# Hybrid attention and feed-forward kernel on eight cores: token layout, load order and place of the own-token gather changed

**Profile.** The page is one execution under the profiler, slowest core; times in us unless marked ns, Lnnn a source line. Parts: engine busy times, 40 slices in busy tenths (PEclk is TensorE's granted clock), DMA queues, the critical chain, the costliest instruction groups (busy, mean ns, idle before and its releaser), DMA issues.

```text
span 253.9 us, 6568 instructions; the slowest of 8 cores (249.0 to 253.9 us)
## 1 busy us (share of the span) xinstructions
PE 233.6 (92%) x2527; PEld 155.3 (61%) x2527; DVE 168.8 (66%) x444; ACT 135.2 (53%) x224; POOL 79.8 (31%) x105
## 2 busy tenths in 40 slices
PE   1999969999999999899879888999999999999995
PEld 1797548888749586545436554665555555566554
DVE  3741330378936799787798999979989978532223
ACT  4585220012485573853445554566776676757762
POOL 4003000000006074796998632363122221212210
PEclk9999997999999999999999999999999999999999
DMA  6999981000000271831732720300000000000002
GB/s 167 267 262 293 267 289 76 17 4 0 3 1 0 68 193 52 223 88 37 188 92 68 194 58 22 89 3 3 3 3 3 0 3 3 4 0 4 3 0 83
DMA packets 21136, 19.87 MB, mean 78 GB/s; under 512 B 8050, under 2 KB 20082, under 8 KB 20978
## 3 DMA queue, kind: packets, MB, share of 16 engines
q1 hardware_dynamic: 21070, 19.45, 27.7%
q10 hardware_dynamic: 36, 0.00, 0.0%
HBM read 10.37 MB, written 0.52 MB: 43 GB/s over the span
## 4 chain that ended last, share of the span: by engine, by line
PE 53%; DVE 20%; SPq 10%; DMA 8%; ACT 5%; issue 3%; DVEq 0%; ACTq 0%
PE ps L969 12%; PE ps L1109 11%; PE ps L1052 10%; PE ps L1125 9%; DVE pm L803 7%; DMA region_k<-in_wq_a 6%; SPq L323 4%; PE ps L1186 3%; DVE region_p L768 3%; PE ps L948 2%; DVE ps L800 2%; PE ps L1025 2%; DVE region_p L780 1%; PE ps L1031 1%; DVE region_p L776 1%
## 5 line engine op out<-in xcount | busy, mean ns | idle before, releaser
L665 ACT ACTIVATE region_p<-ps 128x1024 f32<-128x1024 f32 (+3 forms) x96 | 69.1, 772 | 41.4 <-PE ps L1109 41.4
L803 DVE TENSOR_REDUCE pm<-ps 128x1 f32<-128x512 f32 (+2 forms) x116 | 71.1, 649 | 9.4 <-PE ps L1052 7.0
L1052 PE MATMUL ps<-region_k,qst 96*32 96x512 bf16 (+3 forms) x640 | 49.0, 353 | 6.3 <-DVE pm L803 3.4
L465 POOL TENSOR_TENSOR region_p<-region_p,seen 128x128 int32<-128x128 int32 x64 | 28.5, 455 | 74.7 <-ACT region_p L665 74.6
L1109 PE MATMUL ps<-qst,region_k 98*128 98x256 bf16 (+7 forms) x384 | 38.5, 242 | 0.9 <-ACT region_p L665 0.4
L1125 PE MATMUL ps<-region_p,vu 128*17 128x256 f32 (+7 forms) x768 | 38.3, 317 | 0.0
L1109 PEld LDWEIGHTS ps<-qst,region_k 98*128 98x128 bf16 x384 | 29.3, 97 | 13.2 <-ACT region_p L665 5.3
L1052 PEld LDWEIGHTS ps<-region_k,qst 96*32 96x32 bf16 x640 | 13.9, 94 | 25.7 <-DVE pm L803 12.3
L1125 PEld LDWEIGHTS ps<-region_p,vu 128*17 128x17 f32 x768 | 19.9, 97 | 15.5 <-issue 1.8
L800 DVE CUSTOM_DVE_ANT_0 ps<-ps,masks 128x128 f32<-128x128 f32 (+3 forms) x44 | 21.5, 495 | 3.6 <-PE ps L1052 3.1
L418 POOL TENSOR_TENSOR region_p<-region_p,region_r 128x1024 f32<-128x1024 f32 x4 | 9.5, 2366 | 41.7 <-ACT region_p L530 41.7
(11 more groups left out here) (133 smaller groups left out, 290.8 us busy)
## 6 DMA issues: line engine op xcount, KB each, us to landing
region_k<-hml SPq DMA_DIRECT2D x24, 256.0 KB, 3.2
region_r<-in_rope SPq DMA_DIRECT2D x1, 2048.0 KB, 19.7
x<-in_x SPq DMA_DIRECT2D x3, 512.0 KB, 8.5
qst<-hml SPq DMA_DIRECT2D x24, 64.0 KB, 2.8
region_k<-in_wvT_a SPq DMA_DIRECT2D x1, 1024.0 KB, 14.1
region_k<-in_wkT_a SPq DMA_DIRECT2D x1, 1024.0 KB, 15.2
region_k<-in_woT_a SPq DMA_DIRECT2D x1, 1024.0 KB, 17.7
region_k<-in_wq_a SPq DMA_DIRECT2D x4, 256.0 KB, 11.4
```

The source lines that it names most:

```text
L465: pool.tensor_tensor(tile, tile, seen[:, :].unsqueeze(1).to_broadcast([P, HG, OT]), ALU.mult).then_inc(hid_ok, 1)
L665: act.activation(prob[:, s % SLOTS_P, :, off:], ps[:, bank:bank + 2, :].rearrange("p b (h t) -> p (b h) t", t=QB)[:, :, off:], ACT.Exp, sc ...
L803: dve.tensor_reduce(to, bank[:, 0:keys], AX.X, ALU.max).then_inc(mx_done, 1)
L1052: last = pe.matmul(ps[h * COLS:(h + 1) * COLS, bank, 0:keys], qst[0:KROWS, u * HG + h, (j * GT + a) * OT:(j * GT + a + 1) * OT], kst[0:KRO ...
```

**Starting point.**

| what | before |
|---|---|
| times of three runs | 253.63, 274.86, 275.01 us (median 274.86) |
| profiled execution, span of its slowest core (core 3) | 253.9 us |
| spans of the eight cores | 249.0 to 253.9 us |
| PE (TensorE) busy | 233.6 us (92%) |
| DVE (VectorE) busy | 168.8 us (66%) |
| ACT (ScalarE) busy | 135.2 us (53%) |
| POOL (GpSimd) busy | 79.8 us (31%) |
| DMA | 19.87 MB in 21136 packets, 20082 of them under 2 KB |
| chain of waits, by engine | PE 53%, DVE 20%, SPq 10%, DMA 8%, ACT 5% |

**Computes.**

```python
x = x + attn_a(layernorm(x), W_q, W_k, W_v, W_o)      # linear attention: kv = k^T v, no softmax, 16 heads of 64
x = x + ffn(layernorm(x), weight, disha)              # x @ weight.T + pooled(x) @ disha
x = x + attn_b(layernorm(x), wq, wk, wv, wo, biases)  # 16 heads of 16, rotary, causal softmax
x = x + ffn(layernorm(x), weight, disha)

def ffn(x, weight, disha):       # disha: 64 x 256
    result = einsum('bsd,od->bso', x, weight)
    pooled = x.reshape(..., 4, 64).sum(axis=-2)
    return result + pooled @ disha
# x: 2 sequences x 2048 tokens x 256, float32
```

**Change tried.** The loads of x put four consecutive tokens of each group of 512 into one partition, so that a partition's part of a group is one stretch of 4 KB; the copy that follows the third transposition puts the tokens back into the old order, and the gather of the own tokens becomes 16 transfers in place of 4. The loads of the feed-forward weight and of disha are issued behind those of W_q, disha with 128 rows in place of 256. The product that gives the column mean (`mean_w`, `w_sum`) and its subtraction follow the matrix product with W_q. SyncE issues the gather of the own tokens ahead of group 2's stacking, with waits for x, for the rotary cosines of groups 0 and 1 and for the sines of group 0.

```diff
--- before.py
+++ after.py
@@ -217,7 +217,7 @@
     u_sb = chain_part(PAIRS * D).rearrange("p (r d) -> p r d", d=D)
     kvT = chain_part(PAIRS * DKA).rearrange("p (r d) -> p r d", d=DKA)
     g_sb = chain_part(KC * D).rearrange("p (c d) -> p c d", c=KC)
-    dsh = chain_part(KC * D).rearrange("p (c d) -> p c d", c=KC)
+    dsh = chain_part(D)
     xn1 = chain_part(2 * GT * D).rearrange("p (s t d) -> p s t d", s=2, t=GT)
 
 
@@ -306,21 +306,21 @@
 
     @block.sync
     def _(sp):
-        x_dram = io["x"].rearrange("(t p) d -> p t d", p=P)
+        x_dram = io["x"].rearrange("(g p j) d -> p g j d", p=P, j=GT)
         for j in range(2):
-            sp.dma_start(x[:, j, :], x_dram[:, j, :]).then_inc(x_first[j], 16)
-        sp.dma_start(x[:, 2:GT, :], x_dram[:, 2:GT, :]).then_inc(x_in[0], 16)
+            sp.dma_start(x[:, j:j + 1, :], x_dram[:, 0, j:j + 1, :]).then_inc(x_first[j], 16)
+        sp.dma_start(x[:, 2:GT, :], x_dram[:, 0, 2:GT, :]).then_inc(x_in[0], 16)
         for g in range(1, GROUPS):
-            sp.dma_start(x[:, g * GT:(g + 1) * GT, :], x_dram[:, g * GT:(g + 1) * GT, :]).then_inc(x_in[g], 16)
+            sp.dma_start(x[:, g * GT:(g + 1) * GT, :], x_dram[:, g, :, :]).then_inc(x_in[g], 16)
         sp.dma_start(wvT_a, io["wvT_a"].rearrange("(c p) n -> p c n", p=P)).then_inc(wv_in, 16)
         sp.dma_start(wkT_a, io["wkT_a"].rearrange("(c p) n -> p c n", p=P)).then_inc(wk_in, 16)
-        sp.dma_start(weff[:, :, :], io["ffn_wT"].rearrange("(c p) n -> p c n", p=P)).then_inc(ffn_in, 16)
-        sp.dma_start(dsh, io["disha"].rearrange("(c p) n -> p c n", p=P)).then_inc(ffn_in, 16)
         sp.dma_start(woT_a, io["woT_a"].rearrange("(c p) n -> p c n", p=P)).then_inc(wo_in, 16)
         wq_heads = io["wq_a"].rearrange("(i k q) n -> k q i n", k=4, q=DKA)
         for i, heads in enumerate(((0, 2), (3, 1))):
             for half, head in enumerate(heads):
                 sp.dma_start(wq_a[half * DKA:(half + 1) * DKA, 4 * i:4 * i + 4, :], wq_heads[head]).then_inc(wq_in, 16)
+        sp.dma_start(weff[:, :, :], io["ffn_wT"].rearrange("(c p) n -> p c n", p=P)).then_inc(ffn_in, 16)
+        sp.dma_start(dsh, io["disha"][0:P, :]).then_inc(ffn_in, 16)
         sp.dma_start(wqkvo[:, :, :, :], io["wqkvo"].rearrange("(c p) i n -> p c i n", p=P)).then_inc(layer_in, 16)
         sp.dma_start(biases[:, :, :], io["biases"]).then_inc(layer_in, 16)
         sp.dma_start(rope, io["rope"]).then_inc(rope_in, 16)
@@ -341,9 +341,23 @@
                              m_row[:, n, h * OT:(h + 1) * OT]).then_inc(m_in, 16)
 
 
+        def own_tokens():
+
+            sp.wait_ge(x2_ok, TILES)
+            sp.wait_ge(cos_ok, 4)
+            sp.wait_ge(sin_ok, 2)
+            sp.dma_start(wo_bias, io["bo_b"].partition_broadcast(P)).then_inc(own_in, 16)
+            by_rank = x[:, :, :].rearrange("p (g j) d -> p j g d", j=GT)
+            for a in range(GT):
+                for j in range(GT):
+                    sp.dma_start(xo[a * OT + j:(a + 1) * OT:GT, :, :],
+                                 by_rank[a * OT:a * OT + OT // GT, j, :, :]).then_inc(own_in, 16)
+
         rows_before = {(3, 0): 1}
         for g in range(GROUPS):
             for p, ready in enumerate((hi_ok, mid_ok, low_ok)):
+                if (g, p) == (2, 0):
+                    own_tokens()
                 if (g, p) in rows_before:
                     maxima_rows(rows_before[g, p])
                 sp.wait_ge(ready, g + 1)
@@ -362,12 +376,6 @@
 
         maxima_rows(2)
         maxima_rows(3)
-        sp.wait_ge(x2_ok, TILES)
-        sp.dma_start(wo_bias, io["bo_b"].partition_broadcast(P)).then_inc(own_in, 16)
-        own = x[0:OT, :, :].rearrange("p (g a) d -> p a g d", a=GT)
-        for a in range(GT):
-            sp.dma_start(xo[a * OT:(a + 1) * OT, :, :], own[:, a, :, :]).then_inc(own_in, 16)
-
         for n in range(4, len(BLOCKS)):
             maxima_rows(n)
 
@@ -398,7 +406,7 @@
         pool.affine_select(out=take[:, :], in_=take[:, :], compare_op=ALU.is_ge, fill=-1.0,
                            base=JA - 1, pattern=[[0, 1]], channel_multiplier=-1).then_inc(const_ok, 1)
         pool.wait_ge(ffn_in, 32)
-        pool.tensor_tensor(weff[:, :, :], weff[:, :, :], dsh, ALU.add).then_inc(weff_ok, 1)
+        pool.tensor_tensor(weff[:, :, :], weff[:, :, :], dsh.unsqueeze(1).to_broadcast([P, KC, D]), ALU.add).then_inc(weff_ok, 1)
         pool.wait_ge(weff_ok, 1)
         pool.tensor_tensor(w_sum, weff[:, 0, :], weff[:, 1, :], ALU.add).then_inc(wsum_ok, 1)
 
@@ -467,7 +475,7 @@
         pool.wait_ge(seen_ok, 1)
         for s in range(len(STEPS)):
             if s == FIRST_STEP[UNITS]:
-                pool.wait_ge(own_in, 16 * (GT + 1))
+                pool.wait_ge(own_in, 16 * (GT * GT + 1))
                 pool.tensor_tensor(xo, xo, wo_bias.unsqueeze(1).to_broadcast([P, GROUPS, D]), ALU.add).then_inc(own_bias, 1)
             if s == 0:
                 sines(3)
@@ -502,7 +510,13 @@
             turned(2, g, xT2[:, g % 2, :, :])
 
         def turned_third(g):
-            turned(3, g, xT3[:, g % 2, :, :])
+
+            to = xT3[:, g % 2, :, :].rearrange("p c (n j) -> p c j n", j=GT)
+            for half in range(2):
+                i = TR[3, g] + half
+                act.wait_ge(tr_ok, i + 1)
+                act.activation(to[:, :, 2 * half:2 * half + 2, :],
+                               ps[:, TP + i % 2, :].rearrange("p (c j n) -> p c j n", c=KC, j=2), ACT.Copy).then_inc(tr_sb, 1)
 
         def third_norm(g):
             e = LN[3, g]
@@ -858,9 +872,6 @@
         for n in range(2):
             dve.wait_ge(t1_ok, n + 1)
             dve.tensor_copy(t1[:, 1, n * GTOK:(n + 1) * GTOK], ps[:, T1B[n] + 1, :]).then_inc(t1_dve, 1)
-        dve.wait_ge(mean_ok, 1)
-        dve.tensor_tensor(weff[:, :, :], weff[:, :, :], ps[:, KB, 0:D].unsqueeze(1).to_broadcast([P, KC, D]),
-                          ALU.subtract).then_inc(weffc_ok, 1)
         for n in range(2):
             dve.wait_ge(kv_ok, n + 1)
             dve.tensor_copy(kvT[DKA:P, 4 * n:4 * n + 4, :], ps[DKA:P, TP + n, 0:4 * DKA].rearrange("p (r e) -> p r e", e=DKA)
@@ -870,6 +881,9 @@
             dve.tensor_copy(u_sb[:, 2 * n + 4:2 * n + 6, :], ps[:, n + 2, :].rearrange("p (t d) -> p t d", d=D)).then_inc(u_dve, 1)
         dve.wait_ge(m_ok, 2)
         dve.tensor_scalar(m_sb[:, 1, :], ps[:, KB + 1, 0:D], DKA ** -0.5, None, ALU.mult).then_inc(m_dve, 1)
+        dve.wait_ge(mean_ok, 1)
+        dve.tensor_tensor(weff[:, :, :], weff[:, :, :], ps[:, MB, 0:D].unsqueeze(1).to_broadcast([P, KC, D]),
+                          ALU.subtract).then_inc(weffc_ok, 1)
 
         for g in range(3):
             add_attention(g)
@@ -1149,9 +1163,6 @@
                 last = pe.matmul(ps[:, T1B[n] + c, :], g_sb[:, k, c * P:(c + 1) * P], wvT_a[:, k, n * GTOK:(n + 1) * GTOK],
                                  start=(k == 0), stop=(k == KC - 1))
             last.then_inc(t1_ok, 1)
-        pe.wait_ge(wsum_ok, 1)
-        pe.wait_ge(const_ok, 4)
-        pe.matmul(ps[:, KB, 0:D], mean_w, w_sum, start=True, stop=True).then_inc(mean_ok, 1)
         pe.wait_ge(wk_in, 16)
         pe.wait_ge(tr_sb, TR[1, GROUPS - 1] + 2)
         for n in range(2):
@@ -1178,7 +1189,6 @@
                     if i % 2 == 1:
                         last.then_inc(u_ok, 1)
         pe.wait_ge(wq_in, 16 * 4)
-        pe.wait_ge(weffc_ok, 1)
         for c in range(KC):
             for i, r in enumerate((0, 1, 4, 5, 2, 3, 6, 7)):
                 if c == 0 and i % 2 == 0:
@@ -1186,12 +1196,16 @@
                 last = pe.matmul(ps[:, KB + c, 0:D], wq_a[:, r, c * P:(c + 1) * P], u_sb[:, r, :],
                                  start=(i == 0), stop=(i == PAIRS - 1))
             last.then_inc(m_ok, 1)
+        pe.wait_ge(wsum_ok, 1)
+        pe.wait_ge(const_ok, 4)
+        pe.matmul(ps[:, MB, 0:D], mean_w, w_sum, start=True, stop=True).then_inc(mean_ok, 1)
 
         attend_linear(0)
         attend_linear(1)
         turn_second(0)
         attend_linear(2)
         turn_second(1)
+        pe.wait_ge(weffc_ok, 1)
         ffn(0)
         attend_linear(3)
         ffn(1)
```

**Effect.** Change in run time: +1.7%.

| | before | after |
|---|---|---|
| runs | 253.63, 255.35, 274.86, 275.01 us | 258.37, 260.11, 257.86, 257.35 us |
| ratio after/before | | 1.0171, 95% interval 1.0099 to 1.0243 |
| span of the slowest core in the profiled run | 253.9 us (core 3) | 256.6 us (core 4), its own time 258.37 us |
| mean granted clock of the cores | 0.980 to 1.000, six of eight at 1.000 | 0.973 to 1.000, one of eight at 1.000 |
| first product with W_q, start on the slowest core | 36.73 us | 34.41 us |

A forecast was written before the change was run, and what follows sets the result against it. It took the kernel to be bound by the loads where the change first acts. Gains 1.9 + 0.7 - 0.3 = 2.3 us, less 0.3, left 2.0 us from 253.6, or 251.6; it expected 251.4 us, range 248.8 to 253.6 us.

The forecast's parts named there:

- W_q's landing bounds the front, and taking 512 KB away from in front of it gives 1.9 us: Before the W_q product: TensorE idles 2.44 us until W_q lands; moving 512 KB of feed-forward loads gains about 1.9 us.
- Larger packets for x give another 0.7 us: At the loads of x: larger packets shorten the statistics' 1.9 us wait for x, moving products and W_q; gain 0.7 us.
- The mean product costs about 0.3 us behind the W_q product: Mean product, 0.59 us, moves behind the W_q product, where 0.49 us of waiting hides most; about 0.3 us lost.
- The strided copies and the lateness together cost 0.3 us: ScalarE's strided copy after the third transposition and group 2's late stacking: 0.3 us taken off for both.
- The gather fills 10.5 us of a 10.0 us gap, so the stacking is half a microsecond late: SyncE's queue before group 2's stacking: 17 issues of about 0.6 us, some 10.5 us; stacking at most about 0.5 us late.
- The drop before at the W_q product, which was to be given back: Clock row falls to 0.7 in the W_q product's slice, behind the idle stretch; reason for 251.4 instead of 251.6 us.
- The rival named in the forecast: SyncE's gather issues cost over 1 us, stacking and first maxima rows 7 us late, about 258.5 us; no separate chance given.

**Why the forecast of 0.9% faster came out 1.7% slower.**

The main cause: the change turns the own-token gather from 5 issues of SyncE's queue into 17 and puts them in front of the stacking of key group 2. They hold the queue for 12.4 us (105.52 to 117.89 us on the slowest core) where the queue had been free for about 10 us, the stacking and the first maxima rows behind them leave late, and TensorE waits 1.4 to 2.0 us in front of the first scores on all eight cores. Behind that wait it runs at half clock for up to ten microseconds on seven of the eight. With only this part put into the kernel before, it took 257.4 us for 254.0 us (ratio 1.0146); with all of the change but the 17 issues split between two free stretches of the queue it took 253.8 us (0.9989); with the early place but five issues 253.8 us (0.9981). It is thus neither the place nor the small transfers as such, but an unbroken hold longer than the gap. With the 17 issues in the gather's old place they held up the next user of the queue there, and the time was 260.2 us (1.0248).

Step by step:

- **W_q's landing bounds the front, and taking 512 KB away from in front of it gives 1.9 us: right for one core, wrong for the kernel.** The wait of 2.44 us was read on the slowest core of one execution. Two others waited 1.4 us and five not at all, and in the profiled runs of two further kernels with the old loads no core waited. With the load order and the mean product alone changed the kernel took 253.25 us for 254.0 us: this term and the mean product together measured 0.7 us, where 1.6 us had been counted.
- **Larger packets for x give another 0.7 us: not seen.** The W_q product started at 33.4 to 33.9 us with the old layout and new load order (median of the eight cores 33.7 us). In the four profiled runs with the new layout it started at 32.9 to 36.0 us, with medians of 33.3 to 33.8 us.
- **The mean product costs about 0.3 us behind the W_q product: nearly right.** With only the front changed, the way from the W_q product to the first scores grew by 0.1 us.
- **The strided copies and the lateness together cost 0.3 us: too small.** A copy takes 1121 ns for 592 ns. With the gather in its old place the way from the W_q product to the first scores is 0.8 us longer than with the front alone changed (88.5 to 88.6 us for 87.7 to 87.8 us), and behind the W_q product the copies are the only difference on that way. The late rows then add 1.5 to 2.1 us (90.1 to 90.6 us). The Trainium skill, page "SBUF — State Buffer", section "Door 1: The DMA port swizzle", describes 16-byte lines, and a penalty for each access that crosses into a new one; at a stride of 16 bytes each float32 would fall into a line of its own, and the trace agrees that this is slower (1121 ns for 592 ns). The same page counts a stride of four float32 as free; the measurement differs and decides.
- **The gather fills 10.5 us of a 10.0 us gap, so the stacking is half a microsecond late: this is the step that failed.** The gap was right: with the gather back in its old place it was again 10.0 us on the slowest core (9.6 to 10.0 us on all). The hold was mis-sized. An issue was put at 0.6 us, which for 17 gives 10.2 us; one took 0.74 us from start to start, so that the hold was 12.4 us. The lateness was therefore 2.4 us and not half a microsecond, and 2.6 us by comparison of two cores: with the gather late a core had its stacking ready at 113.93 us, and in the changed kernel the gather let a core whose W_q product started 0.4 us later go on at 116.90 us. The Trainium skill, page "DMA: Bandwidth & Descriptors", section "Issuing engines are not separate DMA queues", calls the time that a sequencer needs to initiate a transfer usually small beside the transfer. The trace does not tell when these transfers of 32 KB landed, so it cannot settle that for one of them; it shows 0.74 us of the queue for each, and by their number this is what made the stacking late.
- **Not in the sum at all: what lateness does to TensorE's clock.** The first wait is short, but it falls into a stretch that was not full before either (3.94 us busy in five before, 2.64 us with the wait, on the slowest cores). With the wait filled by unused products, the scores came just as late in the profiled run, but all eight cores kept the clock: the stretch of the first six rows of scores took 15.8 us instead of the 17.3 to 18.5 us on seven cores. By core spans of these two kernels, full-clock cores averaged 251.7 us, the others 254.3 to 254.8 us, and nearly every core of the changed kernel was among the others (29 of 32 spans; before, 32 of 104). The drop before at the W_q product, which was to be given back, was one core's.

The rival named in the forecast, issues of over 1 us that make the stacking 7 us late, gives 258.5 us, nearly the measured time, by another sum: the issues took 0.74 us, the lateness was 2.4 to 2.6 us, and the clock and a smaller gain of the front made up the rest.

What stays open: how the 4.3 us between the changed kernel and the one with its gather in two parts (258.1 and 253.8 us) divide between lateness and clock. The spans by core put about 1.8 us on the lateness (251.7 us for 249.9 us at full clock) and about 3 us on the clock of a core that loses it. The kernel's time does not confirm the share of the clock: with the wait filled it was 256.6 us (1.0124, interval 1.0082 to 1.0166), which overlaps the changed kernel (1.0099 to 1.0243).

**What to carry to other kernels.**

Count issues, not bytes, when transfers are moved into a gap of a busy queue: multiply their number by the measured start-to-start time (0.74 us here), and compare it with the gap in front of every later user of that queue. Split what does not fit. Read a wait on every core, and in more than one execution, before its length is put into a sum: the slowest core's wait (2.4 us) was worth 0.7 us to the kernel. And in front of a dense TensorE stage a delay of 1.5 to 2 us is to be priced with the clock that may follow it, about 3 us more on a core here.

**What the runs showed of the hardware.**

- 16 transfers of 32 KB within SBUF held SyncE's queue for 11.78 us on every core in the early place, in the old and in the new layout, and for 11.7 to 12.0 us in the late place; four of 128 KB took 2.6 to 3.7 us.
- An ACTIVATE copy of 128x512 float32 out of PSUM takes 592 ns with contiguous output and 1121 ns with a 16-byte stride in the output.
- Which cores lose clock varies from run to run of the same kernel; behind the thin stretch it was seven of eight, and with six products (1.56 us) put in front of the wait all eight kept it in that stretch of the profiled run.
